# A sparse expert layer: inverse table, gathered slots, scattered results

### What does this kernel compute?

```python
x = x + gnn0(layernorm(x), src, dst) + linear_attention(layernorm(x))
# ffn of layer 0, on xf = layernorm(x), (1250, 512)
scores = softmax(xf @ gate_w + gate_b)            # 8 experts
top_w, top_i = top_k(scores, 2)
top_w = top_w / top_w.sum(axis=-1, keepdims=True)
combine = zeros((T, 8)).at[arange(T)[:, None], top_i].add(top_w)
for e in range(8):
    h = gelu(xf @ w1[e] + b1[e])                  # w1[e]: 512 x 1024
    out = out + combine[:, e:e+1] * (h @ w2[e] + b2[e])   # w2[e]: 1024 x 512
x = x + out
# then layer 1: layernorm, graph convolution, attention, one picked expert
```

### What was edited?

The normalised rows are stored in token order (`rows_d`) while they are made. A chain of one-hot products turns the places into the inverse table: for each of 29 slots of 128 places, the token whose row belongs there, with matmuls in bf16. Each slot is gathered from `rows_d` by GpSimd, two slots ahead, and its result is scattered by GpSimd to the rows of `rows_y`, first choices and second choices apart, one row per token. After the last slot, SP and ScalarE load these as plain copies in five groups of tiles. VectorE takes the low weight parts and SP issues the weight loads. The zero filling of `slots_x` at the start is gone. The sums of the biases come after both halves of the tiles.

```diff
-        slots_x = nc.dram_tensor("slots_x", (SLOTS * SLOT, D), F32, kind="Internal").ap()
-        slots_y = nc.dram_tensor("slots_y", (SLOTS * SLOT, D), F32, kind="Internal").ap()
+        rows_d = nc.dram_tensor("rows_d", (N, D), F32, kind="Internal").ap()
+        rows_y = nc.dram_tensor("rows_y", (2 * N + SLOT, D), F32, kind="Internal").ap()
...
-                    fill = slots_x[0:SLOTS * SLOT].rearrange("(p a) d -> p (a d)", p=P)
-                    width = 2 * D
-                    for c in range(SLOTS // 2):
-                        sp.dma_start(fill[:, c * width:(c + 1) * width], zeros[:]).then_inc(s_zfill, 16)
...
+                    for c in range(2):
+                        sp.wait_ge(s_normed, NT + (c + 1) * HALF)
+                        tiles = slice(c * HALF, (c + 1) * HALF)
+                        for rows in (slice(0, EVEN), slice(EVEN, TP)):
+                            sp.dma_start(rows_d.rearrange("(t p) d -> p t d", p=TP)[rows, tiles], rows1[rows, tiles]).then_inc(s_rows, 16)
...
+            def gather(pool):
+                pool.indirect_dma_start(out=slot_r[:], out_offset=None, in_=rows_d,
+                                        in_offset=bass.IndirectOffsetOnAxis(ap=gather_now[:, 0:1], axis=0)).then_inc(s_xl, 16)
...
+                        for n in range(2 * NT):
+                            pe.wait_ge(s_spot, n // NT + 1)
+                            ins = nc.tensor.matmul(bank[:, 3, 0:2 * SUBS], hot_spot[:, n], hot_id[:, n].rearrange("p m s -> p (m s)"),
+                                                   start=n == 0, stop=n == 2 * NT - 1)
+                        ins.then_inc(s_inv_t, 1)
...
-                        V.tensor_copy(place_i[:], slot_row[:]).then_inc(s_pl, 1)
+                        chain(V.tensor_scalar(part_no[:], slot_row[:], -(SLOT - 1) / 2, 1.0 / SLOT, ALU.add, ALU.mult))
+                        chain(V.tensor_scalar(part_no[:], part_no[:], ROUND, None, ALU.add))
+                        chain(V.tensor_scalar(part_no[:], part_no[:], ROUND, None, ALU.subtract))
+                        chain(V.scalar_tensor_tensor(spot[:], part_no[:], -float(SLOT), slot_row[:], ALU.mult, ALU.add))
+                        wide = [TP, 2 * NT, SUBS]
+                        chain(V.tensor_tensor(hot_part[:], smallc[0:TP, 192:192 + SUBS].unsqueeze(1).to_broadcast(wide),
+                                              part_no[:].rearrange("p c t -> p (c t)").unsqueeze(2).to_broadcast(wide), ALU.is_equal))
+                        V.tensor_scalar(hot_id[:, :, 1], hot_part[:], smallc[0:TP, 2:3], None, ALU.mult)
+                        V.tensor_tensor(hot_id[:, :, 0], hot_part[:], smallc[0:TP, 168:168 + 2 * NT].unsqueeze(2).to_broadcast(wide),
+                                        ALU.mult).then_inc(s_part, 1)
+                        for c in range(2):
+                            V.tensor_tensor(hot_spot[:, c * NT:(c + 1) * NT],
+                                            smallc[0:TP, 256:256 + P].unsqueeze(1).to_broadcast([TP, NT, P]),
+                                            spot[:, c].unsqueeze(2).to_broadcast([TP, NT, P]), ALU.is_equal).then_inc(s_spot, 1)
+                        dve.wait_ge(s_inv_t, 1)
+                        chain(V.tensor_scalar(token[:], bank[:, 3, 0:SUBS], float(TP), -1.0, ALU.mult, ALU.add))
+                        chain(V.tensor_tensor(token[:], token[:], bank[:, 3, SUBS:2 * SUBS], ALU.add))
+                        chain(V.tensor_scalar(wrap[:], token[:], float(N), -float(N), ALU.is_ge, ALU.mult))
+                        V.scalar_tensor_tensor(gather_i[:], token[:], 0.0, wrap[:], ALU.max, ALU.add).then_inc(s_ids, 1)
+                        dve.wait_ge(s_ids, 1)
+                        chain(V.scalar_tensor_tensor(wrap[:], token[:], 0.0, smallc[:, 16:16 + SUBS],
+                                                     ALU.is_lt, ALU.mult))
+                        V.tensor_tensor(scatter_i[:], token[:], wrap[:], ALU.add).then_inc(s_ids, 1)
...
-                        pool.wait_ge(s_pl, 1)
-                        for i in range(NT):
-                            for c in range(2):
-                                pool.indirect_dma_start(
-                                    out=slots_x, out_offset=bass.IndirectOffsetOnAxis(ap=place_i[:, c, i:i + 1], axis=0),
-                                    in_=rows1[:, i], in_offset=None).then_inc(s_sc, 16)
+                        pool.wait_ge(s_ids, 1)
+                        nc.gpsimd.tensor_copy(gather_now[:], gather_i[:, 0:1]).then_inc(s_now, 1)
+                        pool.wait_ge(s_now, 1)
+                        pool.wait_ge(s_rows, 64)
+                        gather(pool)
                         tables["pool"] = read_table(pool)
-                        pool.wait_ge(s_sc, 16 * 2 * NT)
...
+                def load_results(eng, c):
+                    total = results_total(eng)
+                    eng.wait_ge(s_sc, total + 1)
+                    eng.sem_inc(s_passed, 1)
+                    rows_c = rows_y[c * N:(c + 1) * N].rearrange("(t p) d -> p t d", p=TP)
+                    for n, (a, b) in enumerate(RESULTS):
+                        for rows in (slice(0, EVEN), slice(EVEN, TP)):
+                            eng.dma_start(got[c][rows, a:b], rows_c[rows, a:b]).then_inc(s_got[n], 16)
...
-                        def w2_low(e):
-                            for f in range(FB):
-                                pool.wait_ge(s_whi, e * FB + f + 1)
-                                nc.gpsimd.tensor_tensor(w2_lo[:, e % 2, f], w2_sb[:, e % 2, f], w2_hi[:, e % 2, f].bitcast(F32),
-                                                        ALU.subtract).then_inc(s_wlo, 1)
-
-                        w2_low(0)
                         table = tables["pool"]
-                        for e in range(1, E0):
-                            w2_low(e)
-                            if e + 1 < E0:
-                                count, base = table[e - 1]
-                                pool.wait_ge(s_ye, base + count + 1)
-                                pool.sem_inc(s_free, 1)
-                                pool.wait_ge(s_free, e)
-                                load_expert(pool, e + 1)
+                        pool.sem_inc(s_sc, 1)
+                        pool.wait_ge(s_xt, 1)
+                        pool.wait_ge(s_ids, 2)
+                        nc.gpsimd.tensor_copy(gather_now[:], gather_i[:, 1:2]).then_inc(s_now, 1)
+                        pool.wait_ge(s_now, 2)
+                        gather(pool)
+                        for e in range(E0):
+                            count, base = table[e]
+                            with pool.Fori(0, count) as i:
+                                g = nc.s_assert_within(base + i, 0, SLOTS - 2, skip_runtime_bounds_check_because=(
+                                    "the experts' slots number SLOTS - 1 at most, as their sizes sum to 2 N"))
+                                pool.wait_ge(s_xt, g + 2)
+                                nc.gpsimd.tensor_copy(gather_now[:], gather_i[:, bass.ds(g + 2, 1)]).then_inc(s_now, 1)
+                                pool.wait_ge(s_now, g * 2 + 3)
+                                pool.sem_inc(s_passed, 1)
+                                gather(pool)
+                                nc.gpsimd.tensor_copy(scatter_now[:], scatter_i[:, bass.ds(g, 1)]).then_inc(s_now, 1)
+                                pool.wait_ge(s_now, g * 2 + 4)
+                                pool.wait_ge(s_ye, g + 2)
+                                pool.sem_inc(s_passed, 1)
+                                pool.indirect_dma_start(
+                                    out=rows_y, out_offset=bass.IndirectOffsetOnAxis(ap=scatter_now[:, 0:1], axis=0),
+                                    in_=y_sb[:], in_offset=None).then_inc(s_ys, 16)
+                                pool.wait_ge(s_ys, g * 16 + 16)
+                                pool.sem_inc(s_sc, 1)
...
-                                sp.dma_start(slot_r[:], slot_rows(slots_x, g + 1)).then_inc(s_xl, 16)
-                                sp.wait_ge(s_ye, g + 2)
-                                sp.dma_start(slot_rows(slots_y, g), y_sb[:]).then_inc(s_yst, 16)
...
+                            sp.wait_ge(s_ye, base + count + 1)
+                            sp.sem_inc(s_passed, 1)
+                            load_expert(sp, e + 1)
+                        load_results(sp, 0)
...
+                        load_results(act, 1)
...
+                        def w2_low(e):
+                            for f in range(FB):
+                                dve.wait_ge(s_whi, e * FB + f + 1)
+                                nc.vector.tensor_tensor(w2_lo[:, e % 2, f], w2_sb[:, e % 2, f], w2_hi[:, e % 2, f].bitcast(F32),
+                                                        ALU.subtract).then_inc(s_wlo, 1)
...
+                        w2_low(0)
...
-                                dve.wait_ge(s_yst, 16 * g + 16)
```

(105 more changed lines are left out.)

24 lines of the change are left out of this document (7 added, 17 removed).

### Where does the old version spend its time?

The page is one execution under the profiler, slowest core; times in us unless marked ns, Lnnn a source line. Parts: engine busy times, 40 slices in busy tenths (PEclk is TensorE's granted clock), DMA queues, the critical chain, the costliest instruction groups (busy, mean ns, idle before and its releaser), DMA issues. The chain is left out here.

```text
span 1254.5 us, 15894 instructions
## 1 busy us (share of the span) xinstructions
PE 1053.5 (84%) x5373; PEld 755.6 (60%) x5373; DVE 578.5 (46%) x1472; ACT 269.2 (21%) x582; POOL 171.6 (14%) x155
## 2 busy tenths in 40 slices
PE   1799999999999505999999999717899989899828
PEld 0355558744444205989988989613577866666526
DVE  4887760135443502554535545365441034845554
ACT  0232230111000103432332333102201122312230
POOL 0000103000000073340412415142000000000000
PEclk9799999999999757999999999958999997989959
DMA  8500012000000355163145145254001000000012
GB/s 273 214 1 1 1 61 93 2 1 0 1 0 1 142 140 185 52 235 124 55 162 185 49 169 187 69 152 150 1 2 34 1 1 1 1 1 2 1 43 82
DMA packets 41311, 90.11 MB, mean 72 GB/s; under 512 B 10379, under 2 KB 11460, under 8 KB 41246
## 3 DMA queue, kind: packets, MB, share of 16 engines
q1 hardware_dynamic: 23970, 49.64, 11.3%
q0 software_dynamic: 15968, 37.05, 9.1%
q10 hardware_dynamic: 1308, 2.56, 0.8%
HBM read 65.79 MB, written 23.41 MB: 71 GB/s over the span
## 5 line engine op out<-in xcount | busy, mean ns | idle before, releaser
L1036 PEld LDWEIGHTS bank<-slot_c,w_sb 128*128 128x128 f32 x1536 | 177.3, 194 | 3.0 <-DVE slot_c L1075 1.2
L1036 PE MATMUL bank<-slot_c,w_sb 128*128 128x128 f32 x1536 | 177.6, 277 | 0.8 <-DVE slot_c L1075 0.8
L1066 ACT ACTIVATE hid<-bank,b_sb 128x128 f32<-128x128 f32 x192 | 70.5, 367 | 203.1 <-PE bank L1036 202.9
L980 POOL TENSOR_TENSOR w_lo<-w_sb,w_hi 128x512 fp32r<-128x512 f32 x64 | 79.9, 1280 | 217.5 <-ACT w_hi L1054 217.5
L1085 DVE CAST hid_hi<-hid 128x128 fp32r<-128x128 f32 x192 | 62.3, 325 | 54.6 <-ACT hid L1066 54.6
L1045 PE MATMUL bank<-w_hi,hid_hi 128*128 128x512 f32 x192 | 77.2, 402 | 0.0
L1045 PE MATMUL bank<-w_lo,hid_hi 128*128 128x512 f32 x192 | 75.1, 391 | 0.0
L1045 PE MATMUL bank<-w_hi,hid_lo 128*128 128x512 f32 x192 | 74.8, 389 | 0.0
L242 PE MATMUL bank<-w_kv,xn_c 128*125 128x512 f32 x160 | 73.0, 599 | 0.0
L1323 PE MATMUL bank<-xn_c,qi 128*128 128x250 f32 x320 | 69.4, 380 | 2.8 <-PEq L1228 2.8
L1323 PEld LDWEIGHTS bank<-xn_c,qi 128*128 128x128 f32 x320 | 61.6, 193 | 10.7 <-issue 3.2
(11 more groups left out here) (302 smaller groups left out, 1791.3 us busy)
## 6 DMA issues: line engine op xcount, KB each, us to landing
w_sb<-in_L_ffn_w POOLq DMA_DIRECT2D x12, 2048.0 KB, 11.1
w_sb<-in_L_ffn_w SPq DMA_DIRECT2D x4, 2048.0 KB, 10.4
slots_x<-zeros SPq DMA_DIRECT2D x14, 512.0 KB, 5.6
slot_r<-slots_x SPq DMA_DIRECT2D x25, 256.0 KB, 2.8
slots_y<-y_sb SPq DMA_DIRECT2D x24, 256.0 KB, 2.0
out_x<-x_res SPq DMA_DIRECT2D x10, 250.0 KB
x_res<-in_x ACTq DMA_DIRECT2D x2, 1120.0 KB
w_kv<-in_L_mix_w_qkv SPq DMA_DIRECT2D x1, 2048.0 KB, 8.3
```

The costliest lines, as they stand in the source:

```text
L980: nc.gpsimd.tensor_tensor(w2_lo[:, e % 2, f], w2_sb[:, e % 2, f], w2_hi[:, e % 2, f].bitcast(F32), ALU.subtract).then_inc(s_wlo, 1)
L1036: ins = nc.tensor.matmul(hid_p[:, f % 4], w1_sb[:, q, b, f * P:(f + 1) * P], slot_c[:, b], start=b == 0, stop=b == KB - 1)
L1066: nc.scalar.activation(hid[:, f], hid_p[:, f % 4], ACT.Gelu, bias=b1_sb[:, q, f:f + 1]).then_inc(s_gelu, 1)
```

### What were the times without the change?

| | |
|---|---|
| time, median of 3 | 1263.16 us (1262.92 to 1272.64) |
| profiled execution: time, span | 1256.42 us, 1254.5 us |
| busy: PE, DVE, ACT, POOL | 84%, 46%, 21%, 14% |
| stage from 441 to 484.2 us of the span: PE busy | 1.12 us of 43.2 |
| stage from 484.2 to 810 us: PE busy, granted clock | 317.64 us of 325.8, 0.99 |
| stage from 810 to 870 us: PE busy, DVE busy | 21.83 us, 34.78 us of 60 |

### What happened to the run time?

| | before | after |
|---|---|---|
| time, median | 1263.72 us (1262.92 to 1272.64) | 1220.32 us (1218.78 to 1220.49) |
| profiled execution: time, span | 1256.42 us, 1254.5 us | 1220.39 us, 1218.6 us |
| busy: PE, DVE, ACT, POOL | 84%, 46%, 21%, 14% | 87%, 49%, 22%, 7% |

A forecast was written before the change was run, and what follows sets the result against it. Three places were taken to lie on the path: scatter issue at the gate, slot-row waits among the experts, GpSimd's gathers of results. 1263 - 25 - 4 - 8 = 1226 us, range 1212 to 1240.

The forecast's parts named there:

- one gather in place of twenty scatters: Gate stage: TensorE idles while GpSimd issues twenty scatters; with inverse table and single gather, first product near 459, 25 us gained.
- The VectorE steps for the table: Gate stage: four small VectorE steps, three of 580 elements and two of 1280, about 6 us, scaled from 0.75 us for 512.
- the slot rows fetched ahead: Expert stage: TensorE's waits for slot rows sum to 4.9 us; gathering one slot earlier than needed removes about 4 us.
- the low parts on VectorE: Expert stage: low weight parts cost VectorE 6 us per expert, barely fitting beside a hidden product of 7.3 us; nothing booked.
- loads without gathers: Results after the experts: GpSimd's gathers pace VectorE, 41.7 us to the last normalisation; loads without gathers save about 12 us.
- the bias sums: Results stage: bias sums now come last, ahead of ScalarE's scaled copies, which returns about 4 us, leaving net 8 us.
- The way to slower: Expert slots: GpSimd awaits each scatter, scatters collide with weights; 2 us in each of 24 slots, 1274 us; slower 0.02.

### Why was the prediction right, and where its steps missed?

The main cause of the gain is the gate's stage. Before, GpSimd issued twenty scatters of token rows one after another, at 1.49 us each, while TensorE stood still. With 18 of the 20 left out in the kernel before, the stretch from the gate's logits to the first expert product fell from 58.6 to 32.9 us and the time from 1262.0 to 1237.1 us; with the inverse table and a single gather it is 35.8 us. That is 22.8 us less than before, the largest part of the 35.9 us between the two traces.

- Gate, forecast 25 us for one gather in place of twenty scatters: measured 22.8. The mechanism held. From the slot rows to the first product the forecast had 18 us and the trace has 20.9. The issue of the first gather came 8.1 us behind the slot rows, as forecast. (The VectorE steps for the table were put at 6 us; by the forecast's own scale of 0.75 us for 512 elements they sum to 7, and they took 5.6.) The stage then ended 9.8 us behind the end of that issue, where I had set 7.7 from the kernel before, and the first product came 1.9 us behind the stage's end instead of 1. The forecast let the gather's landing or the reading of the loop counts behind it set the end. Moving GpSimd's reads of these counts into its idle time left the stage at 35.8 us, so GpSimd's reads don't. The end stayed 10.7 us behind VectorE's last step with and without that move, which points to the reads of the counts by VectorE, but no run shows it by itself.
- Expert stage, forecast 4 us for the slot rows fetched ahead, nothing for the low parts on VectorE: measured 5.6 us. TensorE's waits for slot rows went, as forecast, but the price of nothing was wrong. The low parts on VectorE by themselves, in the kernel before, took the stage from 322.7 to 317.9 us and these waits from 4.9 to 0.7 us: GpSimd, with nothing to subtract, issued the next expert's weights 13.4 us ahead of the following slot's rows instead of 9.9, and the rows met the end of that traffic only. So this part alone brings 4.8 of the 5.6 us. What the early gather brings without it wasn't run; the forecast's mechanism for its 4 us is not shown. That eight subtractions fit beside the hidden products was right: TensorE idled 0.2 us in 317.1.
- Results, forecast 12 us for loads without gathers less 4 us for the bias sums, net 8: measured 6.7, and 7.2 when plain stores, GpSimd's gathers and the old place of the bias sums were put back. The 12 us held: from the first addition of results to the last normalisation are 29.2 us instead of 41.7, 12.5 us less (the forecast's own figures for VectorE's work sum to 32 us and would have left 10). The forecast had the first addition no earlier; it came 2.6 us earlier behind the last expert result, which makes 15.1 us. The bias sums returned nothing: with the weights issued by GpSimd, ScalarE waited 5.18 us for them, TensorE not at all. The other 8.4 us of the 15.1 went back elsewhere.
- Next layer's weights, no term: the weights of the next layer were issued on SP's queue behind 2.5 MB of results, four of the issues took 3.8 to 5.9 us each, and TensorE's first product waited 8.95 us for them. It started 39.7 us behind the last expert result, not earlier than in the kernel before (38.8). The gain of the stage came behind it: in the kernel before, TensorE waited 7.0 us there for the second half of the rows. With the weights issued by GpSimd the first product started at 33.3 us and the stage took 75.4 us instead of 81.0: 5.6 of the 8.4 us come from the place of issue, and 1.8 us of waiting for the same weights stayed. The Trainium skill, "DMA: Bandwidth & Descriptors", section "Issuing engines are not separate DMA queues", says that issuing on several engines only saves the time of issue. The trace doesn't contradict it: the last of the six issues began 10.7 us earlier, and the product started 6.7 us earlier.
- Start, no term: the trace of after is 4 us earlier when the gate begins. With the zero filling of DRAM put back 2.3 us of it returned, and the mean difference between four traces with the whole filling (7 MB) and four with none of it or 2 MB is 2 us; the rest is spread. VectorE pauses ahead of the second window of its count of edges, for 1.7 us in the former and 0.33 us in the latter; what it waits for wasn't shown. The Trainium skill, "Runtime: NRT & Kernel Launch", section "Instruction fetch mechanics", says that a taken branch can force a fetch by DMA; the pauses stand right behind a loop of run-time length, which fits, and no run here isolates it.
- End, no term: the last stretch, which the change doesn't touch, took 359.9 us in the trace of before and 362.7 to 365.6 us in all seven others. So the profiled execution of before was a short one there, which explains 3 to 6 of the 7.5 us between 35.9 us by the traces and 43.4 us by the medians.
- The way to slower, a scatter of results that holds up the next gather, didn't come: over the experts TensorE has no wait for slot rows at all, though GpSimd waited 44.8 us in sum for scatters to land, and the stage took 317.1 us with the scatters and 317.0 us with plain stores.

So the sum, 37 us forecast against 35.9 us by the traces, came so near by luck, as misses stood on both sides: 4.0 at the start and 1.6 among the experts against 2.2 at the gate, 1.3 at the results and 3.2 at the end. The median fell further, by 43.4 us, and the measured 1220.3 us lie 6 us below the forecast 1226.

### What carries over to other kernels?

Twenty small indirect DMAs were a serial cost of the engine that issued them, 1.49 us each. Once the permutation is inverted by a few one-hot matmuls, each consumer step can gather its own rows, and only the first gather is left on the path. When bulk loads are moved to another engine's queue, look at what that engine issues behind them: that transfer, not the bulk, may be the next wait. And before an engine is given work because it has idle time, see which DMA issues stand behind that work in the engine's order.

### What did the runs show of the hardware?

VectorE's casts of the hidden parts took 325 ns on average while GpSimd took the low parts, and 225 ns with the low parts on VectorE alone, in the kernel before and in the same kernel with that one edit. Its rows in that order: tile shapes and count, then busy us and mean ns of one.

```profile
L1085 DVE CAST hid_hi<-hid 128x128 fp32r<-128x128 f32 x192 | 62.3, 325 | 54.6 <-ACT hid L1066 54.6
```

```profile
L1084 DVE CAST hid_hi<-hid 128x128 fp32r<-128x128 f32 x192 | 43.2, 225 | 48.1 <-ACT hid L1058 48.1
```

The Trainium skill, "SBUF — State Buffer", section "SBUF: two separate sides", describes a pair of ports that these two engines lock against each other; the rows agree, though no run here isolates the ports. The same subtraction of 128 x 512 took 1280 ns on GpSimd and 682 ns on VectorE.

Four of the six issues of the next layer's weights and biases on SP's queue took 3.8 to 5.9 us each, behind ten loads of results (2.5 MB) on the same queue; in the kernel before, where no results were loaded there, the same four took 0.4 to 0.8 us. All six on GpSimd's queue took 0.55 to 0.80 us each.
